# A feed-forward layer whose last 3072 columns are done by seven block products instead of eight

### Which function is being tuned?

```python
h = layer_norm(x, ln2_g, ln2_b)
x = x + gelu(h @ w_ff1 + b_ff1) @ w_ff2 + b_ff2
return x @ w_d + b_d
...
x = _layernorm(x + attn_block(x))
x = _layernorm(x + gated_ffn(x))
```

### What was edited?

FF1 of the first 1024 columns stays as it was (blocks n = 0 to 3). The other 3072 columns are cut into 12 units of 512 columns by 1024 tokens, in two sets (q) each. A set has seven products M1 to M7 of four matmuls each, where eight were needed; ScalarE copies M5 and M2 (`fq`), VectorE forms the four blocks from the products in `fE` and `fC`, ScalarE applies gelu. GpSimd forms the weight sums of each set and VectorE the token sums of each half of the tokens. The FF2 products of the unit before stand behind M2, M3, M1 and M6, all in banks 0 and 1; the add behind M3 is done in two halves. Weights come unit by unit, each twice, since the tokens are in two halves. The w_d tiles come after the units: eight steps with one FF2 tile of the last unit and one tile of w_d, then eight steps with one tile of w_d and two groups of the gated part. `newton` is now called for each tile right behind its statistics. The diff, cut to its core:

```diff
+    FUNITS = range(12)
+    FSETS = [("f", k, q) for k in FUNITS for q in range(2)]
+    def ftsum(p, x):
+        return FT[p][:, (x - 1) * 2048:x * 2048].rearrange("p (c n) -> p c n", c=4)
...
+    def ffillers(k, q):
+        if k == 0:
+            return [("b", 3, 2 * q + n // 2, n % 2) for n in range(4)]
+        return [("f", k - 1, 4 * q + n) for n in range(4)]
+    def fadds(f, n):
+        if f[0] == "b":
+            return [f[1:3]] if f[3] == 1 else []
+        return [f + (0,), f + (1,)] if n == 1 else [f]
+    def fdone(k, t):
+        return ("f", k, t, 1) if k < 11 and t % 4 == 1 else ("f", k, t)
 
...
+        def ff2_half(k, t, hf, b):
+            for hc in range(4):
+                mm = e.matmul(bank(b), gtile(k, hc, t),
+                              F2[k % 2][:, hc * 1024 + hf * 512:hc * 1024 + hf * 512 + 512],
+                              start=(hc == 0), stop=(hc == 3))
+            return mm
+        def ff_down(f, n):
+            if f[0] == "b":
+                half_second(*f[1:])
+                return
+            k, t = f[1], f[2]
+            pe.wait_ge(*d_f2[k % 2].at(k))
+            pe.wait_ge(*a_ge.at(("f", k, 1, "F")))
+            done = fadds(f, n)
+            for hf in range(2):
+                take(hf)
+                mm = ff2_half(k, t, hf, hf)
+                if len(done) == 2:
+                    mm.then_inc(*p_s(done[hf]))
+            if len(done) == 1:
+                mm.then_inc(*p_s(f))
+            free[0], free[1] = v_r.at(done[0]), v_r.at(done[-1])
+        def ff_set(k, q):
+            p, u = k // 6, ("f", k, q)
+            A = lambda i, j: fblk(k, q, i, j)
+            fill = ffillers(k, q)
+            pe.wait_ge(*g_w.at(u))
+            take(bM5)
+            prod(bM5, fwsum(q, 3), tok(p, 1, 1))
+            take(bM2)
+            prod(bM2, fwsum(q, 2), tok(p, 0, 0)).then_inc(*p_m(u + ("Q",)))
+            ff_down(fill[0], 0)
+            take(bM4)
+            pe.wait_ge(*v_t.at(("f", p, 21)))
+            prod(bM4, A(1, 1), tok(p, 1, 0)).then_inc(*p_m(u + ("4",)))
+            take(bM3)
+            prod(bM3, A(0, 0), tok(p, 0, 1)).then_inc(*p_m(u + ("3",)))
+            ff_down(fill[1], 1)
+            take(bM1)
+            prod(bM1, fwsum(q, 1), ftsum(p, 1)).then_inc(*p_m(u + ("1",)))
+            ff_down(fill[2], 2)
+            take(bM6)
+            pe.wait_ge(*a_q.at(u))
+            prod(bM7, A(0, 1), ftsum(p, 3))
+            prod(bM6, A(1, 0), ftsum(p, 2)).then_inc(*p_m(u + ("6",)))
+            ff_down(fill[3], 3)
+            free[bM5] = a_q.at(u)
+            free[bM4] = v_m.at(u + ("C",))
+            free[bM1] = free[bM3] = v_m.at(u + ("S",))
+            free[bM7] = free[bM6] = v_m.at(u + ("F",))
+        def ff_last(t):
+            b = 2 * fpair[t]
+            take(b, b + 1)
+            pe.wait_ge(*d_f2[1].at(11))
+            pe.wait_ge(*a_ge.at(("f", 11, 1, "F")))
+            ff2_half(11, t, 0, b)
+            ff2_half(11, t, 1, b + 1).then_inc(*p_s(("f", 11, t)))
+            free[b] = free[b + 1] = v_r.at(("f", 11, t))
 
         def quad(k, q, m):
 
@@ -800,24 +911,24 @@
 
         for hc in range(8):
             ff1(0, hc)
-        for n in range(12):
+        for n in range(3):
             for hc in range(8):
                 ff1(n + 1, hc)
             for tile in range(4):
-                second(n, tile, s_f2[n // 4], "f2_%d" % (n // 4))
-        for s in range(20):
-            if s < 16:
-                second(12 + s // 4, s % 4, s_f2[3], "f2_3")
+                second(n, tile, 1, "f2_0")
+        for _, k, q in FSETS:
+            ff_set(k, q)
+        for s in range(16):
+            if s < 8:
+                ff_last(s)
+            wd_tile(s)
             for k in range(2):
-                if s < 12:
-                    ff1(13 + s // 4, 2 * (s % 4) + k)
-                elif s < 16:
-                    gated(0, 2 * (s - 12) + k, 0, "wg0", p_gt, a_si)
-                else:
-                    gated(0, 2 * (s - 16) + k, 1, "wu0", p_up, v_g)
-            if 2 <= s < 18:
-                wd_tile(s - 2)
+                if 8 <= s < 12:
+                    gated(0, 2 * (s - 8) + k, 0, "wg0", p_gt, a_si)
+                elif s >= 12:
+                    gated(0, 2 * (s - 12) + k, 1, "wu0", p_up, v_g)
 
         for n in range(3):
             for hc in range(8):
...
+        def ff_add(f):
+            k, t = f[1], f[2]
+            i = 8 * (k // 6) + t
+            b, cols = (2 * fpair[t] if k == 11 else 0), slice(0, 1024)
+            if len(f) == 4:
+                cols = slice(f[3] * 512, f[3] * 512 + 512)
+            ve.wait_ge(*p_s.at(f))
+            ve.wait_ge(*v_r.at((i // 4, i % 4) if k in (0, 6) else fdone(k - 1, t)))
+            e.tensor_tensor(rrow(i)[:, cols], rrow(i)[:, cols], bank(b, 2)[:, cols],
+                            ALU.add).then_inc(*v_r(f))
+        def ff_adds(f, n):
+            for x in fadds(f, n):
+                if f[0] == "b":
+                    second(*x)
+                else:
+                    ff_add(x)
+        def ff_set(k, q):
+            u = ("f", k, q)
+            fill = ffillers(k, q)
+            before = FSETS[FSETS.index(u) - 1] if u != FSETS[0] else None
+            ff_adds(fill[0], 0)
+            ve.wait_ge(*p_m.at(u + ("4",)))
+            ve.wait_ge(*a_q.at(u))
+            if before:
+                ve.wait_ge(*a_ge.at(before + ("F",)))
+            e.tensor_tensor(fE[:, 0:512], bank(bM4), fq[k // 6][:, 0:512],
+                            ALU.subtract).then_inc(*v_m(u + ("E",)))
+            ve.wait_ge(*p_m.at(u + ("3",)))
+            e.tensor_tensor(fC[:, :], bank(bM3, 2), fq[k // 6][:, :], ALU.add).then_inc(*v_m(u + ("C",)))
+            ff_adds(fill[1], 1)
+            ve.wait_ge(*p_m.at(u + ("1",)))
+            e.tensor_tensor(fE[:, 512:1024], bank(bM1), fq[k // 6][:, 512:1024],
+                            ALU.subtract).then_inc(*v_m(u + ("D",)))
+            ve.wait_ge(*v_m.at(u + ("D",)))
+            e.tensor_tensor(fE[:, :], fE[:, :], bank(bM1, 2), ALU.add).then_inc(*v_m(u + ("S",)))
+            ff_adds(fill[2], 2)
+            ve.wait_ge(*p_m.at(u + ("6",)))
+            ve.wait_ge(*v_m.at(u + ("S",)))
+            e.tensor_tensor(fE[:, :], fE[:, :], bank(bM7, 2), ALU.add).then_inc(*v_m(u + ("F",)))
+            ff_adds(fill[3], 3)
...
             ln_stats(48 + i, rrow(i))
-            if i < 14:
-                newton(48 + i)
+            newton(48 + i)
 
         fk = [8]
...
@@ -1183,20 +1350,28 @@
         for c in range(4, 8):
             r = T[:, c * 2048 + 512:c * 2048 + 1024]
             e.tensor_scalar(r, r, pcol(G2, c), pcol(B2, c), ALU.mult, ALU.add).then_inc(*v_h2(c))
-        for n in range(12):
+        for n in range(3):
             for tile in range(4):
                 second(n, tile)
-        for s in range(20):
-            if s < 16:
-                second(12 + s // 4, s % 4)
-            else:
+            if n == 0:
+                ve.wait_ge(*p_f1.at((1, 7)))
+                for x in (1, 2, 3, 12, 21):
+                    ff_token_sum(0, x)
+        for _, k, q in FSETS:
+            ff_set(k, q)
+            n = 2 * (k - 1) + q
+            if 0 <= n < 5:
+                ve.wait_ge(*p_s.at((3, 3)))
+                ve.wait_ge(*p_f1.at((3, 7)))
+                ff_token_sum(1, (1, 2, 3, 12, 21)[n])
+        for s in range(16):
+            if s < 8:
+                ff_add(("f", 11, s))
+            w_out(s)
+            if s >= 12:
                 for k in range(2):
-                    gate_up(0, 2 * (s - 16) + k, frot[fk[0] % 4])
+                    gate_up(0, 2 * (s - 12) + k, frot[fk[0] % 4])
                     fk[0] += 1
-                if s in (17, 18):
-                    newton(48 + s - 3)
-            if 2 <= s < 18:
-                w_out(s - 2)
         for n in range(3):
             for hc in range(8):
...
+        def ff_set(k, q):
+            u, at0 = ("f", k, q), FSETS.index(("f", k, q))
+            ac.wait_ge(*p_m.at(u + ("Q",)))
+            if at0:
+                ac.wait_ge(*v_m.at(FSETS[at0 - 1] + ("D",)))
+            else:
+                ac.wait_ge(*p_s.at((3, 3) if k else (2, 3)))
+            e.activation(fq[k // 6][:, :], bank(bM5, 2), AF.Identity).then_inc(*a_q(u))
+            gv = gview(k)[:, :, q]
+            ac.wait_ge(*p_s.at(fdone(k - 2, 7) if k >= 2 else (2 + k, 3)))
+            for x, src, l in (("C", fC, 1), ("F", fE, 0)):
+                ac.wait_ge(*v_m.at(u + (x,)))
+                for i in range(2):
+                    op = e.activation(gv[:, i, l, :], two(src[:, :])[:, i, :], AF.Gelu,
+                                      bias=pcol(BF1, 4 * (k % 6 + 2) + 2 * i + q))
...
+        def load_ff1(k):
+            r, h = (k % 6 + 2) // 2, 512 * (k % 2)
+            rows = f1_d[r * 128:(r + 1) * 128, :].rearrange("p (c n) -> p c n", c=8)
+            e.dma_start(F1[k % 2][:, :].rearrange("p (c n) -> p c n", c=8),
```

(175 more changed lines are left out.)

10 lines of the change are left out of this document (4 added, 6 removed).

### What does the profiler show before the change?

One profiled execution on the slowest core, in us unless ns is written; L12 is line 12 of the kernel. 1 busy time (PEld: TensorE's weight loads), 2 busy tenths in 40 slices (PEclk: granted clock), 3 DMA queues, 4 the chain that ended last, 5 costly groups with the idle time before them and its releaser, 6 DMA issues.

```text
span 1364.4 us, 18218 instructions; the slowest of 8 cores (1358.4 to 1364.4 us)
## 1 busy us (share of the span) xinstructions
PE 1328.7 (97%) x6332; PEld 612.1 (45%) x6332; DVE 705.8 (52%) x1084; ACT 421.0 (31%) x745; POOL 447.9 (33%) x300
## 2 busy tenths in 40 slices
PE   5999999999999999999999999999999999999995
PEld 4443444454444444444444444444444444444442
DVE  5756875256812211221112555552425678789877
ACT  4722332113773122112212444331112222123443
POOL 0034431216273000000010222225003779877852
PEclk9999999999999999999999999999999999999998
DMA  9673443298756921113010444650010333312423
GB/s 206 177 157 90 94 97 65 41 192 211 136 101 112 181 37 27 31 31 62 1 62 18 110 97 116 151 160 0 0 57 37 93 94 93 93 30 66 153 93 124
DMA packets 123962, 126.10 MB, mean 92 GB/s; under 512 B 92896, under 2 KB 109536, under 8 KB 120928
## 3 DMA queue, kind: packets, MB, share of 16 engines
q1 hardware_dynamic: 120848, 91.05, 25.6%
q0 software_dynamic: 2736, 33.56, 13.5%
q10 hardware_dynamic: 288, 0.33, 0.1%
HBM read 121.24 MB, written 8.39 MB: 95 GB/s over the span
## 4 chain that ended last, share of the span: by engine, by line
PE 91%; DVE 3%; DMA 2%; ACT 1%; issue 1%; DVEq 0%; SPq 0%; ACTq 0%; POOLq 0%
PE PS L603 19%; PE PS L589 16%; PE PS L646 14%; PE PS L636 8%; PE PS L676 7%; PE PS L476 6%; PE PS L505 5%; PE PS L618 4%; PE PS L574 4%; PE PS L490 3%; PE PS L518 2%; DMA xsA<-xkv 1%; PE PS L658 1%; DVE HT L910 1%; DMA HT<-XHa 1%
## 5 line engine op out<-in xcount | busy, mean ns | idle before, releaser
L603 PE MATMUL PS<-S,GB 128*128 128x512 bf16 x1216 | 267.3, 379 | 0.0
L1075 DVE TENSOR_TENSOR R<-R,PS 128x1024 f32<-128x1024 f32 x80 | 97.7, 1222 | 327.6 <-PE PS L603 325.6
L589 PE MATMUL PS<-T,S 128*128 128x512 bf16 x1024 | 225.1, 379 | 0.3 <-ACT GB L1348 0.3
L603 PEld LDWEIGHTS PS<-S,GB 128*128 128x128 bf16 x1216 | 118.9, 98 | 143.6
L1348 ACT ACTIVATE GB<-PS,pv 128x512 bf16<-128x512 f32 x128 | 86.0, 685 | 242.2 <-PE PS L589 242.2
L589 PEld LDWEIGHTS PS<-T,S 128*128 128x128 bf16 x1024 | 100.2, 98 | 121.2 <-issue 0.8
L636 PE MATMUL PS<-T,S 128*128 128x512 bf16 x512 | 112.0, 379 | 0.0
L676 PE MATMUL PS<-WN,GB 128*128 128x512 bf16 x448 | 107.4, 383 | 0.0
L476 PE MATMUL PS<-S,HT 128*128 128x512 bf16 x448 | 102.7, 383 | 3.3 <-DVE HT L910 3.3
L1562 POOL TENSOR_TENSOR acc<-acc,Ering 128x1024 f32<-128x1024 f32 x31 | 66.4, 2140 | 113.3 <-ACT Ering L1291 110.9
L1578 POOL TENSOR_TENSOR xsD<-xsD,BI 128x1024 f32<-128x1024 f32 x16 | 37.7, 2356 | 168.9 <-DMA xsD<-xkv 168.8
(11 more groups left out here) (170 smaller groups left out, 1786.9 us busy)
## 6 DMA issues: line engine op xcount, KB each, us to landing
S<-wff POOLq DMA_DIRECT2D x8, 2048.0 KB, 17.2
xsA<-xkv SPq DMA_DIRECT2D x16, 512.0 KB, 6.2
xsB<-xkv SPq DMA_DIRECT2D x16, 512.0 KB, 4.0
R<-xkv SPq DMA_DIRECT2D x16, 512.0 KB, 11.3
xsD<-xkv SPq DMA_DIRECT2D x16, 512.0 KB, 3.9
WG<-wgT SPq DMA_DIRECT2D x8, 1024.0 KB, 10.9
WU<-wuT SPq DMA_DIRECT2D x8, 1024.0 KB, 13.1
WN<-wdT SPq DMA_DIRECT2D x8, 1024.0 KB, 8.4
```

Of the source, the lines that this page charges most:

```text
L589: mm = e.matmul(bank(b), S[s_f1[q]][:, c * 1024 + hc * 128:c * 1024 + hc * 128 + 128], T[:, c * 2048 + t * 512:c * 2048 + t * 512 + 512], ...
L603: mm = e.matmul(P[pr][:, hf * 512:(hf + 1) * 512], GB[n % 2][:, hc * 512 + tile * 128:hc * 512 + tile * 128 + 128], S[ws][:, hc * 1024 + h ...
L1075: e.tensor_tensor(rrow(i), rrow(i), src, ALU.add).then_inc(*v_r((n, tile)))
```

### How fast was the old version?

| | before |
|---|---|
| time, median of 3 runs | 1378.81 us (1370.73 to 1414.94) |
| profiled execution, its own time | 1365.96 us |
| its span, slowest core | 1364.4 us (cores 1358.4 to 1364.4) |
| TensorE (PE) busy | 1328.7 us, 97% of the span |
| VectorE (DVE) busy | 705.8 us, 52% |
| ScalarE (ACT) busy | 421.0 us, 31% |
| GpSimd (POOL) busy | 447.9 us, 33% |
| chain that ended last | PE 91%, DVE 3%, DMA 2%, ACT 1% |
| between 530 and 700 us, first part of FF1 and FF2 | PE busy 170.00 of 170 us, DVE 30.39 us |
| between 700 and 870 us, w_d among it | PE busy 170.00 of 170 us, DVE 81.01 us |

### What happened to the run time?

Change in run time: +1.2%.

| | before | after |
|---|---|---|
| time, median of 13 runs each | 1377.82 us | 1388.17 us |
| ratio to the kernel before, 95% interval | | 1.0115 [1.0075, 1.0155] |
| span of the profiled execution, slowest core | 1364.4 us | 1386.6 us |
| TensorE busy | 1328.7 us | 1311.2 us |
| VectorE busy | 705.8 us | 891.1 us |

The medians are over all runs, while the ratio leaves out the executions in the slow state, in which the cores of a die show a lower granted clock, so it is not the quotient of the two. The change makes the kernel 1.15% slower, some 16 us. TensorE is busy for 17.5 us less, and the span is 22.2 us longer, so TensorE waits more. First the page of after: span, busy times, and the loads that answer to the earlier trace rows.

The account below looks back on a forecast made before the run. TensorE was taken to bound the feed-forward stretch before, with two new waits for VectorE after. Terms -20.7 + 12 + 16 + 1 = +8 us on lowest times of 1366 and 1371 gave 1378 us, range 1360 to 1394.

Parts of the forecast that it names:

- the term for the w_d section: Stretch after the units: VectorE holds the first eight w_d steps, about 16 us, and the last gelu costs another 1.
- the last gelu: At the last gelu, beside the w_d steps: claimed to cost another 1 us.
- The matmuls saved: FF1 of the last 3072 columns: 672 matmuls in place of 768, so 96 x 0.216 = 20.7 us come off.
- The units' wait for VectorE: FF2 product behind M6: VectorE's add before M1's filler ends some 0.5 us late; 24 sets make 12 us.
- The w_d steps bound by VectorE: First eight w_d steps: VectorE 7.45 us against TensorE's 5.2; 18 us, about 2 hidden in spare banks, so about 16.
- The rival, loads of the units too slow: Smaller weight loads, two per 26 us unit, still take 17.2 us each: about 1450 us; slower by over 2% 0.10.
- The base: The kernel's lowest times before the change, 1366 and 1371 us, to which the sum of +8 us was added.

### Why was the prediction wrong?

The prediction gave 1378 us, which is no change against a median before of 1378.81 us; the kernel became 1.15% slower (1.0115, interval 1.0075 to 1.0155). The step that failed is the term for the w_d section, the stretch from the end of the units to the gated part's first FF2: 16 us for eight w_d steps bound by VectorE and 1 for the last gelu, and nothing for the transposes there or for what stands behind the eighth step. The section lost 33.5 us on the middle one of the eight cores and 42.5 on the slowest. The main cause of that, and so of the slower kernel, is VectorE's chain in the w_d steps: with its inverse root cut from ten small steps to two, the section lost 10.6 to 12.1 us, and the changed kernel took 0.9968 of the kernel before instead of 1.0115, while the same cut in the kernel before gave 0.9971 with an interval that holds 1.

- **The matmuls saved, 20.7 us: right.** Sets of 60 matmuls follow each other every 13.06 us in the units, which is 0.11 us more than 60 matmuls take at the 0.2158 us of before.
- **The units' wait for VectorE, put at 12 us: the place right, the size wrong, 4.2 us.** The prediction added VectorE's durations, 1.22 and 0.69 us, and found the last add of a set 0.5 us late for the FF2 product behind M6. TensorE does stop there, but for 0.11 us; 24 of these and two waits of 0.7 us in the first unit make up 4.0 of the 4.2 us. One reason is that VectorE's instructions overlap: before the change a 512-column subtraction of 0.68 us starts at 1155.21 and the next instruction at 1155.81, and that one, of 1.22 us, is followed at 1156.94. From start to start it is 0.60 and 1.13 us, some 0.09 us less each. The Trainium skill, page "VectorE: DVE Perf Modes", section "The DRAIN you can't avoid", says that the flush after an instruction sets the gap from start to start, and that a next instruction that is not held starts earlier; the 0.09 us here agrees with the latter. In the last set the eight instructions from the add behind M2 to the add in question take 7.40 us (778.89 to 786.29), where their durations sum to about 7.6, so the overlap explains about 0.2 of the 0.4 us; where the rest comes from is open, since the prediction gives no start of the chain.
- **The w_d steps bound by VectorE: the mechanism right, the section mis-sized.** VectorE's turn, the time from one w_d tile's add to the next, was put at 7.45 us against 5.2 of TensorE's work, and measured 7.29. For the eight steps themselves that was enough: with the two 2 MB loads of gated weights split into eight parts each, so that no transpose came late, they lost 14.0 us on every core, where 17 had been put down with the gelu. In these 14.0 are 2.0 us of standing before the first step; the profile names the FF2 add in the same banks as what ended last there, 0.4 us behind the gelu. Three things were missing from the sum. First, VectorE's lag is not done with at the eighth step: in the same run 8.7 to 11.8 us were lost behind it. The ninth w_d tile uses the same pair of PSUM banks as the eighth and waited 5.0 us for its add, and the gate and up blocks behind waited for VectorE, 2.0 us in that run and 6.5 on the slowest core of the change. Second, the second tile's transposed input came late, by 5.3 to 7.3 us over the cores, because its transpose shared the DMA engines with the two 2 MB loads that the change issues right there; with the loads in parts no core waits for one. The slowest core waited another 3.4 us for a later transpose, behind a third 2 MB load. Third, matmuls behind a long wait ran slowly: the 16 behind the 7.3 us wait took 5.89 us to the next group (804.50 to 810.39), where 16 take 3.45.
- **Both parts were seen by taking them away.** On the slowest core the section lost 24.1 us with the full root and the two loads in eight parts, 10.6 with the short root alone and 8.2 with both. So the saved matmuls show once the root is short: 20.7 less 4.2 and 10.6 is 6 us, against 4 measured (0.9968). With the loads in parts too it is 20.7 less 4.2 and 8.2, or 8 us, against 6 measured (0.9956); the two ratios are not told apart by their intervals. Of the 5.1 us that the parts took off the transposes with the short root, 2.3 came back at the ninth tile, whose wait grew from 1.7 to 4.0 us, because VectorE's adds then waited for tiles of x that came late. The short root leaves out most of the inverse root, so no kernel that computes the whole layer was faster than the one before.
- **The rival, loads of the units too slow at 17.2 us each: did not come.** They take 17.1 us, but a unit's two are issued within 1 us of each other (527.67 and 528.60) and run side by side, and no unit waits for one.
- **The base.** The 8 us were added to the lowest times, 1366 and 1371, which hid a forecast of slower behind a number equal to the median. With the terms as measured the sum is -20.7 + 4.2 + 33.5, or 17 us, near the 16 us that the ratio gives; with the slowest core's 42.5 it is 26, where the span of that execution grew by 22.2. That 1378 lay as near to the measured time as it did is in part luck: the units were put down 8 us too high and the w_d section 16 us or more too low.

What stays open: what the loads in parts are worth in time with the full root. The section loses 22.7 to 25.8 us on all eight cores of that run, but its time (1.0066, interval 1.0038 to 1.0093) is not clear of the change's, and in its profiled execution the slowest core was held up by 13.5 us at the first load of w_ff2. That load also comes late, by up to 3.4 us, on some cores of the kernel before with the short root; why is not known. The ninth tile's banks were not changed in any run.

### What carries over to other kernels?

Where a change takes filler matmuls from between steps that feed another engine, write down that engine's whole turn per step and compare it with what TensorE has left per step, to the end of the section and not only for the steps that change: here cutting a chain of ten 128x1 instructions to two gave no certain gain at 10.4 us a step and 20 us at 5.2. For an engine's chain use distances from start to start. And look at what else the new order puts at the same moment, above all large loads next to small transposes that something waits for. Here moving the loads only moved the wait, and splitting them took the transposes' wait away on all cores, while other inputs came late instead.

### What did the runs show of the hardware?

A transpose from SBUF that lands in 3.2 us landed in up to 15.0 with two 2 MB loads in flight. The Trainium skill, page "DMA: Bandwidth & Descriptors", section "Queues, rings and completion order", says that each DMA engine takes turns between the queues it has work for, packet by packet. The trace agrees in that neither shut the other out between 785 and 806 us:

```profile
q0 software_dynamic: 288, 4.19, 60.3%
q1 hardware_dynamic: 3474, 1.91, 32.5%
```

The loads (q0) had 60.3% of the engines' time and the transposes with the input load (q1) 32.5% (columns: packets, MB, share).

TensorE's granted clock fell after waits of several microseconds. Of the windows of the changed kernel, cut at the given times (PE, PEld, DVE, ACT, POOL busy, granted clock, DMA share, GB/s):

```profile
473.20:788.20 315.00, 312.13 (x1413) 137.19 (x1439) 233.31 (x239) 90.18 (x122) 140.79 (x134) 1.00 0.51 78
788.20:855.00 66.80, 46.44 (x189) 19.29 (x192) 44.16 (x107) 24.50 (x23) 18.78 (x8) 0.91 0.72 177
...
800.00:812.00 12.00, 7.50 (x24) 2.92 (x25) 3.78 (x8) 4.38 (x4) 2.35 (x1) 0.72 0.95 217
```

The units run at 1.00 all through. From 800 to 812 us, with the 7.3 us wait in it, the mean is 0.72, a mixture of the two levels of 1.2 and 2.4 GHz; the 2.4 us that the 16 matmuls lost there come on top of the wait.
